# Fourier attention in a twelve-layer stack: eight groups as one stream of 32 units instead of four rounds of eight

**Profile.** How to read it: one execution, slowest core, us unless ns; L and a number is a source line. 1 busy time by engine, 2 the same in 40 slices (tenths; PEclk the granted TensorE clock), 3 DMA queues, 4 the chain that set the end, 5 groups by cost and what they waited for, 6 DMA issues and landing times. The chain is left out here.

```text
span 4488.6 us, 103588 instructions
## 1 busy us (share of the span) xinstructions
PE 3979.4 (89%) x43122; PEld 2985.1 (67%) x43122; DVE 2618.1 (58%) x5484; ACT 1875.0 (42%) x5200; POOL 299.8 (7%) x560
## 2 busy tenths in 40 slices
PE   7988995999999999999999997687688778789867
PEld 6766984677777777777777775576455577466535
DVE  3445114777777777777777765501477545255535
ACT  2221221445445545455545453122466445156523
POOL 0000101000000000000000000101111000000000
PEclk9998997999999999999999999799799788889878
DMA  4110583001111111111011000066444200100000
GB/s 151 60 59 3 187 298 119 30 27 50 52 43 35 52 45 33 61 40 59 30 51 57 21 20 10 36 259 250 150 148 153 68 0 0 35 29 20 11 1 12
DMA packets 116915, 310.46 MB, mean 69 GB/s; under 512 B 29352, under 2 KB 75624, under 8 KB 92016
## 3 DMA queue, kind: packets, MB, share of 16 engines
q1 hardware_dynamic: 113392, 295.61, 19.2%
q0 software_dynamic: 3072, 8.39, 0.5%
HBM read 289.01 MB, written 14.94 MB: 68 GB/s over the span
## 5 line engine op out<-in xcount | busy, mean ns | idle before, releaser
L2524 ACT COPY layers_pT<-banks 128x512 f32<-128x512 f32 x384 | 227.2, 592 | 554.3 <-PE banks L2292 553.6
L2223 PE MATMUL banks<-weights_a,ctx_tiles 128*128 128x256 f32 x1536 | 363.8, 380 | 0.0
L2216 PE MATMUL banks<-ctx_tiles,weights_a 128*128 128x512 f32 x768 | 363.5, 596 | 0.0
L2517 ACT ACTIVATE layers_probs<-banks,layers_negmax 128x256 f32<-128x256 f32 x768 | 354.1, 480 | 14.0 <-DVE layers_negmax L2382 6.8
L2223 PEld LDWEIGHTS banks<-weights_a,ctx_tiles 128*128 128x128 f32 x1536 | 285.8, 191 | 75.9 <-issue 46.4
L2360 DVE TENSOR_TENSOR layers_V<-banks,rows_a 128x512 f32<-128x512 f32 x192 | 132.8, 692 | 221.0 <-PE banks L2223 217.1
L2292 PE MATMUL banks<-const,layers_probs 128*128 128x128 f32 x1536 | 244.6, 282 | 2.8 <-ACT layers_pT L2524 2.8
L2292 PEld LDWEIGHTS banks<-const,layers_probs 128*128 128x128 f32 x1536 | 171.5, 141 | 106.5 <-issue 96.6
L2381 DVE TENSOR_REDUCE layers_negmax<-banks 128x4 f32<-128x1024 f32 x192 | 234.0, 1219 | 3.9 <-PE banks L2284 3.9
L2484 ACT ACTIVATE layers_KT<-banks,layers_less_last 128x256 f32<-128x256 f32 x384 | 162.1, 480 | 157.2 <-PE banks L2216 157.1
L2284 PE MATMUL banks<-layers_KT,layers_qblk 32*64 32x256 f32 x3072 | 211.3, 389 | 0.0
(11 more groups left out here) (702 smaller groups left out, 8435.0 us busy)
## 6 DMA issues: line engine op xcount, KB each, us to landing
ctx_tiles<-in_ctx SPq DMA_DIRECT2D x65, 1028.0 KB, 5.1
weights_a<-in_L_w SPq DMA_DIRECT2D x44, 1024.0 KB, 5.3
l2x_B<-positions SPq DMA_DIRECT2D x32, 1280.0 KB, 5.9
weights_b<-in_L_w SPq DMA_DIRECT2D x32, 1024.0 KB, 6.1
weights_c<-in_L_w SPq DMA_DIRECT2D x16, 1024.0 KB, 7.1
weights_b<-in_L_xattn_w SPq DMA_DIRECT2D x12, 1024.0 KB, 7.4
l0x_key_rows<-in_ctx_rows SPq DMA_DIRECT2D x32, 256.0 KB, 2.6
ctx_tiles<-in_ctx_keys SPq DMA_DIRECT2D x32, 256.0 KB, 2.7
```

The source lines that it names most:

```text
L2216: last = mm(o.rearrange("p (j k) -> p j k", j=2), ca_wk[:, c, m * P:(m + 1) * P], keys, start=c == 0, stop=c == DC - 1)
L2223: last = mm(o[:, b * D:(b + 1) * D], E.ctx[:, tile % 2, c, first:first + P], ca_wv[:, c], start=c == 0, stop=c == DC - 1)
L2517: a(probs[:, cc, i, t], ps[:, t, i % 2 * KW:(i % 2 + 1) * KW], ACT.Exp, bias=negmax[:, cc, t, i:i + 1], accum_out=totals[:, cc, t, i:i + 1 ...
L2524: nc.scalar.copy(pT[:, k % 4].rearrange("p t c x -> p (t c x)"), ps[:, TURN]).then_inc(s["copied"], 1)
```

**Timings so far.**

| what | value |
|---|---|
| time, median of 3 runs | 4497.27 us (4491.02 to 4501.04) |
| profiled execution: its time / its span | 4490.38 us / 4488.6 us |
| busy over the span: TensorE, VectorE, ScalarE | 89%, 58%, 42% |
| first and last start of the layer's normalisation (`four_n`) | 3560.6 us, 3767.6 us |
| window 3626 to 3692 (about the second round): TensorE, VectorE, ScalarE busy; granted clock | 51.72, 34.39, 31.26 us; 0.86 |
| window 3642 to 3680 (most of its units): the same | 33.37, 28.68, 23.84 us; 0.96 |

**Reference program.**

```python
D_MODEL, N_HEAD, D_HEAD, D_KMAP = 256, 16, 16, 128

def _fourier_kernel(x, proj_mat):
    p = jnp.einsum('blhd,dm->blhm', x, proj_mat) / math.sqrt(D_HEAD)
    return jnp.concatenate([jnp.cos(p), jnp.sin(p)], axis=-1) / math.sqrt(D_KMAP)

q = (x @ Wq.T + bq).reshape(Bv, Lv, N_HEAD, D_HEAD)     # x: layer-normalised state
k = (x @ Wk.T + bk).reshape(Bv, Lv, N_HEAD, D_HEAD)
v = (x @ Wv.T + bv).reshape(Bv, Lv, N_HEAD, D_HEAD)
q_prime, k_prime = _fourier_kernel(q, proj_mat), _fourier_kernel(k, proj_mat)
kv = jnp.einsum('blhm,blhd->bhmd', k_prime, v)
out = jnp.einsum('blhm,bhmd->blhd', q_prime, kv).reshape(Bv, Lv, D_MODEL)
return out @ Wo.T + bo                                  # added to the state
```

**Modification.** The loop over rounds is gone: all eight groups are written out as one block, and the units are numbered through from 0 to 31. The first group's projections still stand ahead of the units. Those of group g+1 are placed between the units of group g (turned input and queries and keys in its first unit, values in its second), and the output of group g-1 in the units 2 and 3 of group g; the last output stands behind the units. Statistics and normalisation of group g+2 follow the masks of the first two units of group g. Queries, keys, normalised input and values have two buffers each, taken in turn by the group; bank 7 of the accumulator holds in turn the transposed input, queries and keys, own values, transposed output and output, bank 6 the attention of one group. Semaphores are cleared and the engines meet once, at the end. `project` waits for the queries and keys of a group at its first unit and takes the buffer `hc // NCHK % 2`; `scores`, `reduce_angles`, `mask` and `to_turns` are as before.

```diff
     nc, ps = E.nc, E.ps
     wq, wk, wv, wo = w
     NCHK = 4
-    ROUND = 2
-    CH = ROUND * NCHK
+    ALL = NG * NCHK
     MAGIC = 12582912.0
     TURN = 6.283185
+    TURNS, VALS = 7, 6
     with ExitStack() as st:
...
-        n_sb, stats, nT = sb("n", [ROUND, D]), sb("stats", [ROUND, 9]), sb("nT", [DC, P])
-        qk, v_sb = sb("qk", [ROUND, 4, P]), sb("v", [ROUND, D])
+        n_sb, stats, nT = sb("n", [2, D]), sb("stats", [NG, 9]), sb("nT", [DC, P])
+        qk, v_sb = sb("qk", [2, 4, P]), sb("v", [2, D])
...
-        with nc.Fori(0, NG // ROUND) as pair:
-            g0 = pair * ROUND
-            with nc.Block(no_gpsimd_drain=True) as block:
-
-                @block.tensor
-                def _(pe):
-                    mm, tr = nc.tensor.matmul, nc.tensor.transpose
-                    for gi in range(ROUND):
...
-                    pe.wait_ge(s["qk_ready"], ROUND)
...
-                    project(0)
-                    project(1)
-                    for k in range(CH + 1):
-                        if k + 2 < CH:
-                            project(k + 2)
-                        if k < CH:
-                            scores(k)
-                        if k:
-                            values(k - 1)
-                        if k == NCHK + 2:
-                            transpose_o(0)
-                        if k == NCHK + 3:
-                            output(0)
-                    transpose_o(1)
-                    output(1)
...
-                    xg = [E.x[:, bass.ds(g0 + gi, 1)].rearrange("p a d -> p (a d)") for gi in range(ROUND)]
-                    for gi in range(ROUND):
-                        layer_norm(dve, link, v, s, gi, n_sb[:, gi], xg[gi], stats[:, gi]).then_inc(s["n_ready"], 1)
-                    for gi in range(ROUND):
-                        dve.wait_ge(s["v_psum"], gi + 1)
-                        v.tensor_tensor(v_sb[:, gi], ps[:, 7, 0:D], rows["bv"], ALU.add).then_inc(s["v_ready"], 1)
...
-                    reduce_angles(0)
-                    for k in range(CH):
-                        if k + 1 < CH:
-                            reduce_angles(k + 1)
-                        mask(k)
-                    output(0)
-                    output(1)
...
-                    to_turns(0)
-                    to_turns(1)
-                    for k in range(CH):
-                        act.wait_ge(s["frac_ready"], k + 1)
-                        if k >= 2:
-                            act.wait_ge(s["scores_done"], k - 1)
-                        a(sin[:, k % 2], frac[:, k % 2], ACT.Sin, scale=TURN).then_inc(s["sin_ready"], 1)
-                        act.wait_ge(s["abs_ready"], k + 1)
-                        a(cos[:, k % 2], turns[:, k % 2], ACT.Sin, scale=-TURN, bias=half_pi[:]).then_inc(s["cos_ready"], 1)
-                        if k == NCHK:
-                            take_o(0)
-                        if k + 2 < CH:
-                            to_turns(k + 2)
-                        if k == NCHK + 2:
-                            take_oT(0)
-                    take_o(1)
-                    take_oT(1)
-
-            end_round(nc, handles)
+        with nc.Block(no_gpsimd_drain=True) as block:
...
+                def turn_n(g):
+                    pe.wait_ge(s["n_ready"], g + 1)
+                    if g:
+                        pe.wait_ge(s["v_ready"], g)
+                    if g >= 3:
+                        pe.wait_ge(s["x_done"], g - 2)
+                    for c in range(DC):
+                        last = tr(ps[:, TURNS, c * P:(c + 1) * P], n_sb[:, g % 2, c * P:(c + 1) * P], E.c("ident"))
+                    last.then_inc(s["nT_psum"], 1)
+
+                def queries_keys(g):
+                    pe.wait_ge(s["nT_ready"], g + 1)
+                    for i, wi in enumerate((wq, wk)):
+                        for m in range(DC):
+                            for c in range(DC):
+                                last = mm(ps[:, TURNS, (2 * i + m) * P:(2 * i + m + 1) * P], wi[:, c, m * P:(m + 1) * P], nT[:, c], start=c == 0, stop=c == DC - 1)
+                    last.then_inc(s["qk_psum"], 1)
+
+                def own_values(g):
+                    pe.wait_ge(s["qk_ready"], g + 1)
+                    for c in range(DC):
+                        last = mm(ps[:, TURNS, 0:D], nT[:, c], wv[:, c], start=c == 0, stop=c == DC - 1)
+                    last.then_inc(s["v_psum"], 1)
+
+                def project(hc):
+                    if hc % NCHK == 0:
+                        pe.wait_ge(s["qk_ready"], hc // NCHK + 1)
+                    if hc >= 2:
+                        pe.wait_ge(s["turns_ready"], hc - 1)
...
+                def values(hc):
+                    pe.wait_ge(s["masked"], hc + 1)
+                    g = hc // NCHK
+                    if hc % NCHK == 0:
+                        pe.wait_ge(s["v_ready"], g + 1)
+                        if g:
+                            pe.wait_ge(s["o_ready"], g)
...
+                def turn_o(g):
+                    pe.wait_ge(s["o_ready"], g + 1)
+                    pe.wait_ge(s["v_ready"], min(g + 3, NG))
+                    if g:
+                        pe.wait_ge(s["x_done"], g)
+                    for c in range(DC):
+                        last = tr(ps[:, TURNS, c * P:(c + 1) * P], o_sb[:, c * P:(c + 1) * P], E.c("ident"))
+                    last.then_inc(s["oT_psum"], 1)
+
+                def output(g):
+                    pe.wait_ge(s["oT_ready"], g + 1)
+                    for c in range(DC):
+                        last = mm(ps[:, TURNS, 0:D], oT[:, c], wo[:, c], start=c == 0, stop=c == DC - 1)
+                    last.then_inc(s["y_ready"], 1)
+
+                turn_n(0)
+                queries_keys(0)
+                own_values(0)
+                project(0)
+                project(1)
+                for k in range(ALL):
+                    g, r = k // NCHK, k % NCHK
+                    if k + 2 < ALL:
+                        project(k + 2)
+                    if r == 0 and g + 1 < NG:
+                        turn_n(g + 1)
+                    if r == 2 and g:
+                        turn_o(g - 1)
+                    if r == 3 and g:
+                        output(g - 1)
+                    scores(k)
+                    if k:
+                        values(k - 1)
+                    if r == 0 and g + 1 < NG:
+                        queries_keys(g + 1)
+                    if r == 1 and g + 1 < NG:
+                        own_values(g + 1)
+                values(ALL - 1)
+                turn_o(NG - 1)
+                output(NG - 1)
+
...
+                def statistics(g):
+                    link(v.bn_stats(stats[:, g, 0:6], E.x[:, g]))
+                    v.bn_aggr(stats[:, g, 6:8], stats[:, g, 0:6]).then_inc(s["var_ready"], 1)
+
+                def normalise(g):
+                    dve.wait_ge(s["power_ready"], g + 1)
+                    if g >= 2:
+                        dve.wait_ge(s["nT_psum"], g - 1)
+                    v.tensor_scalar(n_sb[:, g % 2], E.x[:, g], stats[:, g, 6:7], stats[:, g, 8:9], ALU.subtract, ALU.mult).then_inc(s["n_ready"], 1)
+
+                def take_v(g):
+                    dve.wait_ge(s["v_psum"], g + 1)
+                    v.tensor_tensor(v_sb[:, g % 2], ps[:, TURNS, 0:D], rows["bv"], ALU.add).then_inc(s["v_ready"], 1)
...
+                def output(g):
+                    dve.wait_ge(s["y_ready"], g + 1)
+                    link(v.tensor_tensor(ytmp[:], ps[:, TURNS, 0:D], rows["bo"], ALU.add))
+                    v.tensor_tensor(E.x[:, g], E.x[:, g], ytmp[:], ALU.add).then_inc(s["x_done"], 1)
+                    dve.wait_ge(s["x_done"], g + 1)
+
+                statistics(0)
+                statistics(1)
+                normalise(0)
+                normalise(1)
+                take_v(0)
+                reduce_angles(0)
+                for k in range(ALL):
+                    g, r = k // NCHK, k % NCHK
+                    if r == 2 and g + 1 < NG:
+                        take_v(g + 1)
+                    if k + 1 < ALL:
+                        reduce_angles(k + 1)
+                    if r == 3 and g:
+                        output(g - 1)
+                    mask(k)
+                    if r == 0 and g + 2 < NG:
+                        statistics(g + 2)
+                    if r == 1 and g + 2 < NG:
+                        normalise(g + 2)
+                output(NG - 1)
+
+            @block.gpsimd
+            def _(pool):
+                for g in range(NG):
+                    power(E, pool, s, g, stats[:, g, 8:9], stats[:, g, 7:8], 1e-5)
...
+                def take_nT(g):
+                    act.wait_ge(s["nT_psum"], g + 1)
+                    nc.scalar.copy(nT[:].rearrange("p c t -> p (c t)"), ps[:, TURNS, 0:D]).then_inc(s["nT_ready"], 1)
+
+                def take_qk(g):
+                    act.wait_ge(s["qk_psum"], g + 1)
+                    for i in range(4):
```

(147 more changed lines are left out.)

**Estimate beforehand.** TensorE was taken to bound the layer only inside the stream of units; 29 us filling and draining, 143 us units, 28 us moved work and 4 us waits gave 204 us instead of 271; taking 64 us less, 4433 us, range 4419 to 4453.

**Effect.** The kernel now needs 1.8% less time.

The changed kernel takes 4418.4 us (median of four, 4409.08 to 4420.3), the kernel before 4498.76 us in the same series: ratio 0.9817 with a 95% interval of 0.9803 to 0.9831, about 80 us less.

What follows compares the result with a forecast made beforehand.

Steps and rivals of the forecast that it cites:

- TensorE bounds the stream: Inside the stream of units: TensorE is the bound, one unit begins 4.46 us after the one before, 32 units 143 us.
- Work moved into the stream: Between the stream's units: projections, transposes and output add 4 us of TensorE work per group, 28 us for seven groups.
- One filling and draining: Around the one stream: filling and draining paid once instead of four times, with one group less in front, 29 us.
- Where the 32 us lie: In each old round beyond its units: 29 us from first statistics to the steady stream, the rest outputs and barrier.
- Waits in the fixed orders: In the stream: waits in the engines' fixed orders cost about 0.5 us a group, 4 us.
- 64 us instead of the sum's 67: In the stream: VectorE's take of the values may hold up the next angles, so 64 us less, not 67.
- TensorE works at a lower clock in filling and draining: In each old round's filling and draining: TensorE runs at a lower clock; no separate size given.
- The other side: In the stream: inserted work makes TensorE wait, its clock stays at half, units take 8.9 us, kernel 4597 us; slower 0.03.

**Why the prediction was wrong: part of the price was order, not filling.**

The forecast was 64 us less, and 80 us less came. The main cause is the one that the prediction named: four rounds each paid for filling and draining a pipeline, and the stream pays once. With the new order of operations inside, four rounds took 232.6 us for the stage, two 205.3 and one 190.2 us, so the loss of the rounds is worth 42.4 us, the largest part of the 80.6 us. The other 38.2 us are what the same new order gave while the four rounds were kept, and for these the prediction had no term. The step that failed is the one that took all of a round's 32 us beyond its units for filling and draining, and carried 29 us of it over into the stream; measured, that term is 19.8 us. Had the time come out inside the range, it would have been in part luck, as 64 us were put down to the loss of the rounds.

- *TensorE bounds the stream, units at 4.46 us.* Right: weight loads are busy for 143.14 of the stream's 144.40 us and TensorE has no idle time in it.
- *Work moved into the stream, 4 us a group.* Right: a group takes 21.82 us, four units of 4.465 us and 3.96 us.
- *One filling and draining, 29 us.* Wrong by 9.2 us. Reckoned the same way (190.2 us less 32 units, 142.7 us, less seven groups, 27.7 us) it is 19.8 us. By the same reckoning a round had a price of 28.1 us before: a fourth of the stage's 270.8 us without the units, less 3.96 us for its second group. With ScalarE's copies and the first group's output moved alone, all else kept, it was 21.3 us (the stage fell by 27.0 us). With the whole new order in the four rounds, the second group's projections placed between the units as well, it was 18.5 us (the stage fell by another 11.2 us). So it is the order that brought the price down to that of the stream. Before, ScalarE's copy of the attention waited 4.05 us for the values, its copy of the transpose 3.23 us, and the angles of the next units stood behind them; TensorE paused for 1.53 and 2.50 us.
- *Where the 32 us lie: 29 us in front of the steady stream, outputs and barrier the rest.* The 32 us are right as a difference, but not this layout of them. In the second round 28.8 us pass from the first statistics to the projection that opens the stream (3657.10 us), and these hold the scores of two of the eight units already (they start at 3649.45 and 3654.53 us). Behind that projection 37.7 us pass to the next round; six units are 26.8 us of them, and 10.9 us are left, not 3 us. That is where the two copies waited, the first of them three units behind the step that gave the 4.46 us. From its last projection the round needed 24.3 us, the stream 16.4 us.
- *Waits in the fixed orders, 0.5 us a group, 4 us.* Wrong: they are nil. VectorE does wait 0.75 us for the values, but TensorE has work all that time.
- *64 us instead of the sum's 67.* A discount of 3 us for the take of the values ahead of the angles, which held TensorE up nowhere in the stream. With 9.2 and 4 us this closes the gap between 64 and 80.6 us, but for 0.4 us.
- *TensorE works at a lower clock in filling and draining.* Right, and it was left without a price. The granted clock of the stage rose from 0.84 to 0.96 and the same 1504 instructions took 32.9 us less. With matmuls of constants put into the pauses of the kernel before, the queries and keys of a round loaded their weights in 1.87 us instead of 3.49, and the kernel took 25 us less (4476.71 us against 4501.97). "TensorE: Matmul & The Clock Gate" of the Trainium skill, section "HAM oscillation — how this bites in real kernels", describes a kernel whose waits for data in every pass of its loop make each pass start at the lower clock. The trace agrees, though the waits here are not for a DMA: in each of the four rounds of the kernel before, the first sixteen weight loads of queries and keys took 3.48 or 3.49 us, and the second group's, some 6 us later, 1.86 us.
- *The other side: TensorE waits in every unit and stays at the half clock, 4597 us.* It did not come: the granted clock of the stream is 1.00.

The parts were measured apart and overlap: the moved copies take away pauses and, with them, low clock, and the filler works on some of the same pauses, so their 27 and 23 us are not to be added. The split into 42.4 and 38.2 us holds for the new order first and the rounds after it; what the loss of the rounds would give with the old order inside was not run. It rests on one trace for each kernel. The total times, of several runs each, agree with it: under the kernel before lie the new order in four rounds by 38 us, in two rounds by 66 us, and the moved copies alone by 33 us (20 to 41 us by the interval).

**What to carry to other kernels.**

A loop of rounds that each fill and drain a pipeline pays per round: read it as the round's period less its steady units, then go through that remainder line by line, because a part of it may be no filling but small copies that stand in an engine's order ahead of the next unit's work, and those can be moved without touching the rounds. Check the layout of that remainder too: ask how many units are done already where the steady stream begins. A short wait of an idle engine costs nothing by itself; follow what stands behind it in its order. When a pause on TensorE goes, count the matmuls after it as well, by their durations in the stream.

**What the runs showed of the hardware.**

After a pause of 2.50 us on TensorE the third pair of score matmuls ran at the lower clock (0.64 us against 0.39), after one of 1.53 us nine us earlier none did, and with fillers at the end of the round before and 2.50 us of them ahead of its first transposes, the first sixteen loads of a round ran in 1.87 us where they had taken 3.49 us. Work that nobody reads made this kernel 25 us faster (ratio 0.9945).
